# Dense cross-attention stage: projections, queries and output steps moved to other slots of a sequence

### What is the reference?

```python
Q = (q @ W_q.T).reshape(B, T_q, N_HEADS, D_K).transpose(0, 2, 1, 3)
K = (k @ W_k.T).reshape(B, T_k, N_HEADS, D_K).transpose(0, 2, 1, 3)
V = (v @ W_v.T).reshape(B, T_k, N_HEADS, D_K).transpose(0, 2, 1, 3)
Q = apply_rope(Q, cos_q, sin_q)
K = apply_rope(K, cos_k, sin_k)
scores = jnp.einsum('bhqd,bhkd->bhqk', Q, K) / scale
attn = jax.nn.softmax(scores, axis=-1)
out = jnp.einsum('bhqk,bhkd->bhqd', attn, V)
...
return out @ W_o.T
# around it: x = _layernorm(x + xattn(x, ctx_1024, ctx_1024, ...))
```

### Which lines change?

In the slots of sequence `b`, the steps beside the scores and the weighing of values are:

| slot | before | after |
|---|---|---|
| 0 | none | q of b+3 |
| 1 | back of b-1 | out of b-2 |
| 2 | oT of b-1, k of b+3, x of b+3 | back of b-1, k of b+3 |
| 3 | max of b+1, q of b+3, v of b+1, out of b-1 | max of b+1, oT of b-1, x of b+4, v of b+1 |

The rotation of q on VectorE and its sum on GpSimd move from slot 0 (sequence b+2) to slot 2 (sequence b+3); the residual and the statistics of the norm move from slot 3 to slot 1, and the norm is applied in slot 3 of sequence b+2. In slot 1 the output projection now stands ahead of the scores by key, where in slot 3 it stood behind them. The loop begins three slots earlier and ends two later.

```diff
--- before.py
+++ after.py
@@ -1186,7 +1186,7 @@
     NQ = 4
     QUADS = B * NQ
     LEAD = 5
-    FIRST, END = -10, QUADS + 6
+    FIRST, END = -13, QUADS + 8
     KC = CTX // 3
     NC = CTX // KC
     DV = D + 1
@@ -1244,21 +1244,22 @@
             b, i = n // NQ, n % NQ
             if is_quad(n + LEAD):
                 pairs += [("query", n + LEAD, 0), ("query", n + LEAD, 1)]
-            if i == 1 and is_batch(b - 1):
+            if i == 0 and is_batch(b + 3):
+                miscs += [("q", b + 3)]
+            if i == 1 and is_batch(b - 2):
+                miscs += [("out", b - 2)]
+            if i == 2 and is_batch(b - 1):
                 miscs += [("back", b - 1)]
-            if i == 2 and is_batch(b - 1):
-                miscs += [("oT", b - 1)]
             if i == 2 and is_batch(b + 3):
                 pairs += [("k", b + 3, 0)]
-                miscs += [("x", b + 3)]
             if i == 3 and is_batch(b + 1):
                 miscs += [("max", b + 1)]
-            if i == 3 and is_batch(b + 3):
-                miscs += [("q", b + 3)]
+            if i == 3 and is_batch(b - 1):
+                miscs += [("oT", b - 1)]
+            if i == 3 and is_batch(b + 4):
+                miscs += [("x", b + 4)]
             if i == 3 and is_batch(b + 1):
                 pairs += [("v", b + 1, 0)]
-            if i == 3 and is_batch(b - 1):
-                miscs += [("out", b - 1)]
             if is_quad(n):
                 pairs += [("key", n, 0), ("key", n, 1)]
         pair_of, misc_of = {u: i for i, u in enumerate(pairs)}, {u: i for i, u in enumerate(miscs)}
@@ -1345,10 +1346,10 @@
                     load_context(b + CONTEXTS)
                 if i == 2 and is_batch(b + 3):
                     swap_k(b + 3)
+                if i == 0 and is_batch(b + 3):
+                    swap_q(b + 3)
                 if i == 3 and is_batch(b + 1):
                     place_max(b + 1)
-                if i == 3 and is_batch(b + 3):
-                    swap_q(b + 3)
             sp.wait_ge(prefetched, 16 * len(prefetch))
 
         @block.tensor
@@ -1472,21 +1473,22 @@
                     turn_max(b + 1)
                 if is_quad(n + LEAD):
                     scores_by_query(n + LEAD)
-                if i == 1 and is_batch(b - 1):
+                if i == 0 and is_batch(b + 3):
+                    project_q(b + 3)
+                if i == 1 and is_batch(b - 2):
+                    project_out(b - 2)
+                if i == 2 and is_batch(b - 1):
                     turn_back(b - 1)
-                if i == 2 and is_batch(b - 1):
-                    turn_output(b - 1)
                 if i == 2 and is_batch(b + 3):
                     project_k(b + 3)
-                    project_xT(b + 3)
-                if i == 3 and is_batch(b + 3):
-                    project_q(b + 3)
+                if i == 3 and is_batch(b - 1):
+                    turn_output(b - 1)
+                if i == 3 and is_batch(b + 4):
+                    project_xT(b + 4)
                 if i == 3 and is_batch(b + 1):
                     project_v(b + 1)
                 if is_quad(n):
                     scores_by_key(n)
-                if i == 3 and is_batch(b - 1):
-                    project_out(b - 1)
                 if is_quad(n - 1):
                     weigh_values(n - 1)
 
@@ -1558,15 +1560,16 @@
             act.wait_ge(ones_ready, 2)
             for n in range(FIRST, END):
                 b, i = n // NQ, n % NQ
-                if i == 2 and is_batch(b - 1):
-                    take_oT(b - 1)
+                if i == 0 and is_batch(b + 3):
+                    take_q(b + 3)
                 if i == 2 and is_batch(b + 3):
                     take_k(b + 3)
-                    take_xT(b + 3)
                 if i == 3 and is_batch(b + 1):
                     take_max(b + 1)
-                if i == 3 and is_batch(b + 3):
-                    take_q(b + 3)
+                if i == 3 and is_batch(b - 1):
+                    take_oT(b - 1)
+                if i == 3 and is_batch(b + 4):
+                    take_xT(b + 4)
                 if i == 3 and is_batch(b + 1):
                     take_v(b + 1)
                 if is_quad(n):
@@ -1644,16 +1647,16 @@
                     row_max(n + LEAD, 1)
                     if (n + LEAD) % NQ == 3:
                         add_old((n + LEAD) // NQ)
-                if i == 0 and is_batch(b - 2):
+                if i == 1 and is_batch(b - 2):
+                    add_residual(b - 2)
+                if i == 2 and is_batch(b - 1):
+                    normalise(b - 1)
+                if i == 2 and is_batch(b + 3):
+                    turn_q(b + 3)
+                if i == 3 and is_batch(b - 2):
                     norm.apply(nc, dve, b - 2)
-                if i == 1 and is_batch(b - 1):
-                    normalise(b - 1)
-                if i == 0 and is_batch(b + 2):
-                    turn_q(b + 2)
                 if i == 3 and is_batch(b + 3):
                     turn_k(b + 3)
-                if i == 3 and is_batch(b - 1):
-                    add_residual(b - 1)
 
         @block.gpsimd
         def _(pool):
@@ -1673,12 +1676,12 @@
             nc.gpsimd.memset(v_one[:], 1.0).then_inc(ones_ready, 1)
             for n in range(FIRST, END):
                 b, i = n // NQ, n % NQ
-                if i == 0 and is_batch(b + 2):
-                    add_q(b + 2)
+                if i == 2 and is_batch(b + 3):
+                    add_q(b + 3)
                 if i == 3 and is_batch(b + 3):
                     add_k(b + 3)
-                if i == 3 and is_batch(b - 1):
-                    norm.gpsimd(nc, pool, b - 1, passed)
+                if i == 1 and is_batch(b - 2):
+                    norm.gpsimd(nc, pool, b - 2, passed)
 
 
 def ffn_quantised_weights(buf, w1T, conv_w, conv_b, w2T):
```

### What does the profiler show before the change?

One profiled execution on the slowest core, in us unless ns is written; L12 is line 12 of the kernel. 1 busy time (PEld: TensorE's weight loads), 2 busy tenths in 40 slices (PEclk: granted clock), 3 DMA queues, 4 the chain that ended last, 5 costly groups with the idle time before them and its releaser, 6 DMA issues. The chain is left out here.

```text
span 1924.6 us, 48598 instructions
## 1 busy us (share of the span) xinstructions
PE 1699.2 (88%) x16548; PEld 1275.2 (66%) x16548; DVE 1310.4 (68%) x4860; ACT 1000.7 (52%) x3354; POOL 765.4 (40%) x1377
## 2 busy tenths in 40 slices
PE   2999999999868988985999799669999999998698
PEld 2666666666435655653999577547777777776687
DVE  1999999999344555554788577457777777777322
ACT  1666666666413443445333355367676767674343
POOL 1334444444311111110111465257777777775122
PEclk9999999999879999997999899879999999999899
DMA  8723424323324222210000000266666666662200
GB/s 216 248 105 110 136 95 148 106 89 127 128 66 133 69 68 71 68 36 2 2 1 2 1 2 2 59 140 174 166 170 170 171 169 168 169 171 67 95 18 18
DMA packets 215883, 190.20 MB, mean 99 GB/s; under 512 B 148452, under 2 KB 190260, under 8 KB 215636
## 3 DMA queue, kind: packets, MB, share of 16 engines
q1 hardware_dynamic: 192916, 136.08, 25.7%
q10 hardware_dynamic: 22720, 51.00, 9.2%
HBM read 94.42 MB, written 76.28 MB: 89 GB/s over the span
## 5 line engine op out<-in xcount | busy, mean ns | idle before, releaser
L2483 POOL TENSOR_SCALAR l1xa_probs<-l1xa_probs,l1xa_inverse,l1xa_gain 112x282 f32<-112x282 f32 (+2 forms) x768 | 347.3, 471 | 160.3 <-DVE l1xa_inverse L2410 160.3
L1588 DVE TENSOR_REDUCE l0xa_less_old<-l0xa_ps_r 112x2 f32<-112x750 f32 x128 | 114.3, 936 | 115.8 <-PE l0xa_ps_r L1408 115.6
L2337 ACT ACTIVATE l1xa_probs<-l1xa_ps_s,l1xa_neg_max 112x282 f32<-112x282 f32 (+1 forms) x512 | 191.7, 386 | 0.0
L1078 DVE MATCH_REPLACE8 l0sa_left<-l0sa_top,l0sa_left 128x112 f32<-128x112 f32 x672 | 167.0, 259 | 0.7 <-issue 0.5
L1134 POOL TENSOR_TENSOR l0sa_probs<-l0sa_kept,l0sa_exps 128x448 f32<-128x448 f32 x64 | 65.1, 1018 | 256.1 <-issue 188.0
L2417 DVE COPY l1xa_probsT<-l1xa_ps_r 128x448 f32<-128x448 f32 x256 | 143.3, 616 | 19.6 <-PE l1xa_ps_r L2222 17.1
L2337 ACT ACTIVATE l1xa_probs<-l1xa_text,l1xa_neg_max 112x77 f32<-112x77 f32 x256 | 93.3, 364 | 116.7 <-DVE l1xa_neg_max L2402 116.7
L2222 PE MATMUL l1xa_ps_r<-all_ident,l1xa_probs 112*96 112x112 f32 (+2 forms) x1024 | 134.3, 277 | 14.6 <-DVE l1xa_probsT L2417 7.1
L1076 DVE MAX8 l0sa_top<-l0sa_left 128x8 f32<-128x112 f32 x672 | 136.3, 262 | 0.3
L888 PE MATMUL l0sa_ps_r<-l0sa_audio,ctxp_w_k_audio 128*128 128x282 f32 x512 | 136.4, 405 | 0.2
L896 PE MATMUL l0sa_ps_r<-ctxp_w_v_audio,l0sa_audio 128*126 128x512 f32 (+1 forms) x288 | 135.7, 599 | 0.4
(11 more groups left out here) (270 smaller groups left out, 3995.9 us busy)
## 6 DMA issues: line engine op xcount, KB each, us to landing
scratch_k<-l0sa_keys SPq DMA_DIRECT2D x32, 750.0 KB, 4.1
l1xa_kT<-scratch_k ACTq DMA_DIRECT2D x64, 375.0 KB, 4.7
scratch_v_audio<-l0sa_values SPq DMA_DIRECT2D x32, 504.0 KB
scratch_rel<-l1xa_rel SPq DMA_DIRECT2D x32, 444.5 KB, 6.7
l1xa_v<-scratch_v_audio ACTq DMA_DIRECT2D x32, 384.0 KB
l1xa_skew<-scratch_rel SPq DMA_DIRECT2D x32, 269.5 KB, 3.4
scratch_spread<-l1xa_probs SPq DMA_DIRECT2D x64, 134.8 KB, 5.7
l0xa_context<-in_ctxT SPq DMA_DIRECT2D x16, 375.0 KB, 3.7
```

The lines of the kernel that those rows point to most:

```text
L1078: ins = nc.vector.match_replace(left[:, n % 2, i, :], top8[:, n % 2, i, r, :], source[:, i, :], TAKEN)
L1588: nc.vector.tensor_reduce(less_old[:, b % 2, first:first + NQ + 1:NQ], banks(("query", n, half))[:S, :, 0:CTX], AX_X, ALU.max, negate=True ...
L2337: last = nc.scalar.activation(probs[:, n % PROBS, h, to:end], sources[j], ACT.Exp, bias=neg_max[:, n % 2, j, h:h + 1], accum_out=total[:, ...
L2483: last = nc.gpsimd.tensor_scalar(at, at, inverse[:, n % 2, j, h:h + 1], gain[:, j:j + 1], ALU.mult, ALU.mult)
```

### What were the times without the change?

| | before |
|---|---|
| time, median of 3 runs | 1926.92 us (1925.13 to 1930.23) |
| profiled execution, its own time | 1926.43 us |
| span in the profile | 1924.6 us |
| busy over the whole span | PE 1699.2, DVE 1310.4, ACT 1000.7, POOL 765.4 us |
| stretch 700 to 750 us, inside the changed stage | PE 44.53, DVE 27.45, ACT 20.02, POOL 6.46 us busy of 50; granted clock 1.00 |
| starts of the slots of one sequence (first TensorE instruction) | slot 0 at 737.16, slot 1 at 741.01, slot 2 at 745.08, slot 3 at 750.55, the next slot 0 at 757.94 us |

### Faster or slower?

About level: a run takes 0.32% less time than it did.

| | before | after |
|---|---|---|
| time, median | 1928.88 us (11 runs, 1923.38 to 1932.61) | 1923.32 us (11 runs, 1915.11 to 1926.18) |
| ratio after / before | | 0.9968, 95% interval 0.9953 to 0.9983 |
| span of the profiled execution | 1924.6 us | 1921.5 us |
| the changed stage, from the first context load to the last residual | 368.7 us | 362.7 us |
| one sequence in the steady part of the stage | 20.78 us | 19.88 us |

The account below looks back on a forecast made before the run. TensorE was taken to bound the stage, busy 44.53 of 50 us; slots of 3.83 + 4.07 + 5.60 + 7.1 make about 20.6 us a sequence, saving some 3 us over 16 sequences: 1923.5 us, range 1914 to 1931.

Parts of the forecast that it names:

- slots 0 and 1 would take in the projections for nothing: Slots 0 and 1: q projection (1.15 us) and output projection (1.12 us) fill TensorE's waits; slots keep 3.83 and 4.07 us.
- slot 1 would keep its 4.07 us: Slot 1: output projection (1.12 us) replaces the turn back (0.65 us) and fills the 0.40 us wait; length stays 4.07 us.
- slot 2 would grow by 0.15 us: Slot 2: gets 0.65 us of work and gives 0.5 us, so plus 0.15, to 5.60 us.
- x would have to wait in slot 3 for ScalarE's copy of the turned output: Slot 3: turned output and turned x share a single bank; x starts 1.3 to 1.65 us after the turning starts.
- The sum: All four slots: 3.83 + 4.07 + 5.60 + 7.1, about 20.6 us a sequence; 0.2 us saved, some 3 us over 16 sequences.
- filling and emptying the pipeline: Start and end of the stage: the longer pipeline changes the time by a microsecond at most.
- the way to slower: Slot 2: q swap queued behind eight k placements delays row maxima some 0.5 us a sequence: 1934 us; slower given 0.09.

### Why was the prediction right, and where its steps were not?

The prediction was 1923.5 us, range 1914 to 1931, with 53% for within 0.3% and 38% for faster by over 0.3%; the kernel took 1923.32 us, a ratio of 0.9968. The time was right to 0.2 us, and that was luck. Two steps missed in opposite directions and largely made up for each other: the saving in each sequence was forecast too small, and the loss at the start was put at almost nothing. The kernel before also has a median of 1928.88 us over its 11 runs, not the 1926.92 of three runs from which the forecast was counted. The gain was about 6 us (0.32%, 95% interval 0.17 to 0.47%) where 3.4 were forecast, and fell just into the class that was held the less likely.

**Main cause of the outcome.** The kernel became faster because the q projection (1.15 us) was put into the 1.12 us for which TensorE waited in slot 0 for VectorE's row maxima, and so left the full slot 3. With only the steps of q and x moved, q's rotation among them, a sequence took 19.60 us in place of 20.78 and the kernel 1909.61 us beside 1922.82 before, ratio 0.9934; with only the output steps moved it took 1927.66, ratio 1.0023. A smaller part, 0.24 us a sequence, came from the earlier rotation of q. As the change orders them, the output steps are no part of the gain: in the full change a sequence takes 19.88 us. What spoils them is one wait, for the buffer that the turned output and the turned x share: with x turned behind the v projection a sequence of the full change took 19.23 us, less than with the q steps alone.

**That slots 0 and 1 would take in the projections for nothing: right.** The scores by key begin 2.0 us into slot 0 with and without the q projection ahead of them, and the slot is 3.83 us (3.85 before).

**That slot 1 would keep its 4.07 us: mis-sized.** It fell to 3.83. Its end was set by ScalarE, which issued q's placements (the DMAs that put the rotated q where the scores read it) right ahead of an exponential; the change rotates q earlier, and they are issued earlier. In the kernel before with nothing but that rotation moved, by one slot, slot 1 was 3.83 us too.

**That slot 2 would grow by 0.15 us: near.** It grew by 0.03, to 5.50 us.

**That x would have to wait in slot 3 for ScalarE's copy of the turned output: right; its size, 1.3 to 1.65 us from one step's start to the other's: mis-sized.** It is 0.85 us. The 1.08 us between TensorE's step and the copy in the trace of before was read as the time that a released wait takes; ScalarE was in fact issuing placements until just before the copy. With nothing issued there it is 0.45 us, and x starts 0.06 us after the copy's end, where some 0.2 were added. Against this, a term was missing: the output projection used to stand between the scores by key and the weighing of values and covered ScalarE's exponentials, and without it the next slot waits 0.20 us for them. Slot 3 came to 6.72 us, where 7.1 were forecast. With x turned behind the v projection the wait was gone and a sequence took 19.23 us.

**The sum, 0.2 us saved a sequence, 3 us in all: more than four times too small.** It is 0.90 us, of which 0.67 in slot 3 and 0.24 in slot 1.

**That filling and emptying the pipeline would change by a microsecond at most: this step failed.** The start lost 5.5 us: 1.9 until the first scores by key and 3.6 in the first two sequences. There SyncE issues eleven loads of later weights in one go ahead of the k swap (the DMA without which VectorE cannot rotate k), TensorE stands idle for 5.28 us (3.68 before) and then runs at the lower clock for longer. With those loads spread over eleven slots the full change took 1914.59 us beside 1932.68 of the kernel before, ratio 0.9905, and its first two sequences 41.1 us in place of 48.5; the kernel before with the same spreading had 0.9988. So of the 11.9 us that the thirteen later sequences gained, nearly half was given back at the start. That the q swap now stands ahead of these loads and puts the k swap off by 1.2 us explains only a part: with the steps of q and x alone moved, in the same order of SyncE's queue, the first two sequences lost 1.0 us. What made the stretch at the lower clock longer in the full change stays open.

**That late swaps of q could hold VectorE up and cost time (the way to slower): not seen in the steady part.** There the rotation of q starts 0.34 us after the normalised output's step, in VectorE's own order (745.50 to 745.84), with no wait recorded. The q swap does queue there behind the k placements, from 737.10, when q is ready, to 741.78, and is still in time.

The 1.9 us until the first scores by key are only argued. The trace shows that x and q are now made before k there, that ScalarE's copy of x waits until GpSimd has filled two buffers with ones (6.4 us), and that the first k projection therefore starts 8.8 us after the first load in place of 4.5; some of the delay is made up again. No run isolates it, and the size is uncertain: the four kernels with the new start need 47.8 to 49.4 us until the first scores by key, and of those that make k first the kernel before needs 47.35, with its loads spread 46.9, with only the output steps moved 46.7, and with only the rotation moved 51.0.

### What carries over to other kernels?

Move work into a wait only where the trace shows one on the bottleneck engine, and test the parts of a spread by themselves: here one step of 1.15 us into a wait of 1.12 gave most of the gain, and the other half of the spread took some back, by a new wait that it made. Two steps that share one buffer should not follow each other directly on a full engine; with independent work between them, 0.65 us a sequence came back here. Before taking the time from a producer to its consumer as the cost of a wait, look at what else the consumer's queue was issuing, and look at the start of a pipeline by itself: a queue that is free in the steady part can be blocked there by one-time loads, and a step moved to the front can meet an initial fill that nothing waited for before.

### What did the runs show of the hardware?

- Issuing DMAs occupied ScalarE's queue: three to four small placements took 1.9 to 2.9 us in the steady part, and 3.37 us for three at one place at the start. An exponential behind them in program order started 0.1 us after the last issue, though its input had been ready.
- The idle time that the trace shows before a matmul understated what the wait cost: 0.43 us shown, 0.65 us gained when it went, since matmuls without a wait start before the modelled end of those ahead (0.25 us after the start of a step whose row has 0.41 us).
- After 5.28 us of idle time in the second sequence (until 594.20) the steps of TensorE that take 0.9 us ran at about 1.6 until after 602 us; after 3.68 us of it (until 592.81) they were back at 0.92 us at 597.47. The granted clock from 590 to 605 us was 0.66 and 0.89. The length of the idle time alone does not order this: with only the steps of q and x moved it was 6.01 us (until 593.08), and the steps were back at 0.92 us at 598.56, with a granted clock of 0.77 over the same stretch.
